# Order of loads and of the early work in a two-batch audio tower block

**Trace summary.** One profiled execution on the slowest core, in us unless ns is written; L12 is line 12 of the kernel. 1 busy time (PEld: TensorE's weight loads), 2 busy tenths in 40 slices (PEclk: granted clock), 3 DMA queues, 4 the chain that ended last, 5 costly groups with the idle time before them and its releaser, 6 DMA issues.

```text
span 49.5 us, 1147 instructions; the slowest of 8 cores (47.8 to 49.5 us)
## 1 busy us (share of the span) xinstructions
PE 42.0 (85%) x266; PEld 31.0 (63%) x266; DVE 31.6 (64%) x130; ACT 24.0 (49%) x67; POOL 14.9 (30%) x40
## 2 busy tenths in 40 slices
PE   0899959609999967999999999999999999959800
PEld 0343436219586726698999999999997953326400
DVE  0600460075584299999999959269978999837520
ACT  1900020394839499005989897999152023274000
POOL 1788400005639003540000700000701697830000
PEclk9999999995559999999999999999999999998555
DMA  0297999998000000000000000000000000000353
GB/s 0 56 202 161 232 294 263 259 301 253 25 0 0 0 7 13 7 0 0 0 0 0 0 0 0 0 13 0 0 0 7 0 0 7 0 0 0 136 207 134
DMA packets 2502, 3.19 MB, mean 64 GB/s; under 512 B 240, under 2 KB 1792, under 8 KB 2496
## 3 DMA queue, kind: packets, MB, share of 16 engines
q1 hardware_dynamic: 2464, 3.10, 22.3%
q0 software_dynamic: 32, 0.02, 0.8%
HBM read 2.53 MB, written 0.59 MB: 63 GB/s over the span
## 4 chain that ended last, share of the span: by engine, by line
PE 53%; DMA 13%; issue 10%; POOL 6%; DVE 4%; SPq 4%; ACT 3%; POOLq 0%; DVEq 0%; ACTq 0%
PE psum L874 13%; DMA w_raw<-w_qkv_dram 13%; PE psum L856 7%; PE psum L815 5%; PE psum L921 5%; PE psum L891 4%; PE psum L946 3%; PE psum L899 3%; PE psum L940 3%; PE psum L909 3%; POOL rstd L319 2%; PE psum L881 2%; PE psum L830 2%; PE psum L804 2%; DVE result L652 1%
## 5 line engine op out<-in xcount | busy, mean ns | idle before, releaser
L946 PE MATMUL psum<-warm 128*128 128x512 bf16 x32 | 10.0, 436 | 1.4 <-DVE warm L489 1.4
L874 PE MATMUL psum<-w_hi,yt 128*128 128x416 f32 x18 | 5.7, 369 | 0.4 <-DVE yt L556 0.4
L231 POOL TENSOR_TENSOR q_norm<-q_exp,q_rsum 128x288 f32<-128x288 f32 x2 | 1.9, 956 | 12.0 <-DVE q_rsum L579 12.0
L946 PEld LDWEIGHTS psum<-warm 128*128 128x128 bf16 x32 | 3.0, 107 | 3.9 <-issue 2.1
L921 PE MATMUL psum<-mix,q_ch 97*128 97x224 f32 (+1 forms) x24 | 5.1, 356 | 0.0
L314 POOL TENSOR_TENSOR rstd<-var,minus_half 128x1 f32<-128x1 f32 x6 | 3.2, 543 | 5.5 <-DVE var L537 5.4
L815 PE MATMUL psum<-x_tok,seg_pt 128*128 128x193 f32 x12 | 3.4, 418 | 1.5 <-ACT seg_pt L348 1.5
L921 PEld LDWEIGHTS psum<-mix,q_ch 97*128 97x128 f32 (+1 forms) x24 | 4.3, 189 | 0.3 <-issue 0.3
L874 PE MATMUL psum<-w_lo,yt 128*128 128x416 f32 x12 | 4.2, 352 | 0.0
L874 PEld LDWEIGHTS psum<-w_hi,yt 128*128 128x128 f32 x18 | 3.4, 187 | 1.2 <-issue 1.2
L815 PEld LDWEIGHTS psum<-x_tok,seg_pt 128*128 128x128 f32 x12 | 2.6, 237 | 2.2 <-issue 2.0
(11 more groups left out here) (101 smaller groups left out, 98.2 us busy)
## 6 DMA issues: line engine op xcount, KB each, us to landing
w_raw<-w_qkv_dram SPq DMA_DIRECT2D x2, 304.0 KB, 5.9
x_tok<-x_tok_dram SPq DMA_DIRECT2D x2, 288.0 KB, 5.9
rest_raw<-w_rest_dram SPq DMA_DIRECT2D x1, 304.0 KB, 6.3
x_ch<-x_ch_dram SPq DMA_DIRECT2D x1, 288.0 KB, 4.9
out<-result SPq DMA_DIRECT2D x1, 288.0 KB, 2.3
x_ch<-x_ch_dram SPq DMA_DIRECT2D x1, 192.0 KB, 2.6
out<-result SPq DMA_DIRECT2D x1, 192.0 KB, 1.9
wp_ext<-wp_t_dram SPq DMA_DIRECT2D x1, 168.0 KB, 6.3
```

The source lines that it names most:

```text
L231: return vec.tensor_tensor(by_head(q_norm[b][:, :, half_heads]), by_head(q_exp[b][:, :, half_heads]), q_rsum[b][:, :, g * GH:(g + 1) * GH] ...
L874: last = nc.tensor.matmul(qv_ps(b, t), yt[b][:, c, t * P:(t + 1) * P], w[:, a, 0:QVR], start=(i == 0), stop=(i == len(passes) - 1))
L946: nc.tensor.matmul(bank(free_bank)[:, 0:wide * P].rearrange("p (r c) -> p r c", c=P), still, still.unsqueeze(1).to_broadcast([P, wide, P]) ...
```

**Timings so far.**

| what | value |
|---|---|
| device time, median of 3 runs | 51.48 us (51.21 to 52.08) |
| the profiled execution | 51.03 us, span of its slowest core (core 2) 49.5 us |
| spans of the eight cores | 47.8 to 49.5 us |
| granted clock of the cores | 0.924 (core 2) to 0.994 (core 1) |
| TensorE busy | 42.0 us, 85% |
| VectorE, ScalarE, GpSimd busy | 31.6, 24.0, 14.9 us |
| chain that ended last | TensorE 53%, DMA 13%, issue 10%, GpSimd 6% |
| HBM | 2.53 MB read, 0.59 MB written by this core |

**Reference program.**

```python
scores = einsum("bnqd,bnkd->bnqk", xs, xs) / sqrt(192)
h = einsum("bnqk,bnkd->bnqd", softmax(scores), xs).reshape(B, -1, 192)
# linear attention, 12 heads of 16, on layernorm(h)
q = softmax(x @ Wq.T + bq, axis=-1)      # over the 16 channels of a head
k = softmax(x @ Wk.T + bk, axis=-2)      # over the tokens
v = x @ Wv.T + bv
h = h + (q @ (k.T @ v / 4)) @ Wp.T + bp
# fast feed-forward tree of 21 nodes, depth 11, on layernorm(h)
h = h + gelu(logits on the path taken) @ weights_out
```

**Modification.** No instruction is added, removed or altered; the orders of five queues change. The DMA queue takes x_tok of batch 0 before x_ch of batch 1 and x_tok of batch 1 before the weights. ScalarE copies the blocks and two tiles of h of batch 0 before it rounds weights, and rounds them, and copies the projected router, later. VectorE takes the three sums of batch 0 first, makes the three y of batch 0 together and `w_lo` after them. GpSimd takes its part of `w_lo` after the first three deviations. TensorE transposes the three tiles of y before it makes the values of batch 1, and projects the router between these.

```diff
@@ -238,12 +238,12 @@
 
             sp.dma_start(x_ch[0][:, 0, :, :], x_ch_in[0, :, 0]).then_inc(x_ch_first_loaded, 16)
             sp.dma_start(x_ch[0][:, 1:NT, :, :], x_ch_in[0, :, 1:NT]).then_inc(x_ch_loaded[0], 16)
+            sp.dma_start(x_tok[0][:, :, 0:D], x_tok_in[0]).then_inc(x_tok_loaded[0], 16)
             sp.dma_start(x_ch[1][:, :, :, :], x_ch_in[1]).then_inc(x_ch_loaded[1], 16)
-            sp.dma_start(x_tok[0][:, :, 0:D], x_tok_in[0]).then_inc(x_tok_loaded[0], 16)
+            sp.dma_start(x_tok[1][:, :, 0:D], x_tok_in[1]).then_inc(x_tok_loaded[1], 16)
             sp.dma_start(w_raw[:, 0, :], w_qkv_in[:, 0, :]).then_inc(w_a_loaded, 16)
             sp.dma_start(rest_raw[:, :], w_rest_in).then_inc(rest_loaded, 16)
             sp.dma_start(w_raw[:, 1, :], w_qkv_in[:, 1, :]).then_inc(w_b_loaded, 16)
-            sp.dma_start(x_tok[1][:, :, 0:D], x_tok_in[1]).then_inc(x_tok_loaded[1], 16)
             sp.dma_start(wp_nat[:, :, :], wp_nat_in).then_inc(wp_nat_loaded, 16)
             sp.dma_start(wp_ext[:, :, 0:D], wp_t_in).then_inc(wp_t_loaded, 16)
             sp.dma_start(w_out[:, :], w_out_leaf).then_inc(w_out_loaded, 16)
@@ -318,10 +318,10 @@
                 pool.wait_ge(var2_done, len(PARTS) * b + part + 1)
                 nc.gpsimd.tensor_tensor(rstd2[b][:, tiles], var2[b][:, tiles], minus_half[:, tiles], ALU.pow).then_inc(rstd2_done, 1)
 
-            second_weights_low()
             first_deviations(0, 0)
             first_deviations(0, 1)
             first_deviations(0, 2)
+            second_weights_low()
             first_deviations(1, 0)
             first_deviations(1, 1)
             first_deviations(1, 2)
@@ -425,19 +425,19 @@
 
             nc.scalar.preload_act_table(ACT.Exp)
             exponentials(0)
-            round_weights(0)
             blocks(0)
-            round_rest()
             tokens(0, 0)
+            tokens(0, 1)
             exponentials(1)
-            tokens(0, 1)
             tokens(0, 2)
             blocks(1)
+            round_weights(0)
+            tokens(1, 0)
+            round_rest()
             round_weights(1)
-            project_router()
-            tokens(1, 0)
             round_first(0, 0)
             round_second(0, 0)
+            project_router()
             tokens(1, 1)
             repeat_second(0, 0)
             round_first(0, 1)
@@ -654,13 +654,12 @@
             score_maxima(0)
             shift_scores(0)
             center_router()
-            first_weights_low()
+            segment_sums(0, 0)
+            segment_sums(0, 1)
+            segment_sums(0, 2)
             score_maxima(1)
-            segment_sums(0, 0)
             shift_scores(1)
             copy_router()
-            segment_sums(0, 1)
-            segment_sums(0, 2)
             first_statistics(0, 0)
             first_moments(0, 0)
             first_statistics(0, 1)
@@ -671,10 +670,11 @@
             first_variances(0, 1)
             first_variances(0, 2)
             normalise(0, 0)
+            normalise(0, 1)
+            normalise(0, 2)
             segment_sums(1, 0)
-            normalise(0, 1)
+            first_weights_low()
             segment_sums(1, 1)
-            normalise(0, 2)
             first_statistics(1, 0)
             segment_sums(1, 2)
             left_of_first(0, 0)
@@ -965,14 +965,14 @@
             segment_values(0, 2)
             keep_warm(COEF_BANKS[0], 2)
             transpose_exponentials(1)
-            project_router()
             keep_warm(COEF_BANKS[0], 4)
+            transpose_tile(0)
+            transpose_tile(1)
+            transpose_tile(2)
             segment_values(1, 0)
             segment_values(1, 1)
-            transpose_tile(0)
+            project_router()
             segment_values(1, 2)
-            transpose_tile(1)
-            transpose_tile(2)
             queries_and_values(0, 0)
             queries_and_values(0, 1)
             queries_and_values(0, 2)
```

**Outcome.** Slower: a run takes 8.0% more time than it did.

The changed kernel takes 56.39 us, median of 4 runs (55.12 to 57.06), beside 51.78 us, median of 4 (51.21 to 52.19), for the kernel before: 1.080 times as long, interval 1.049 to 1.111. The ratios compare undisturbed executions alone (55.12 and 55.81 us with the change), so this one is smaller than the quotient of the medians, which are of all executions in this document. The profiled execution took 55.12 us, span 53.6 us on its slowest core (core 1), against 51.03 and 49.5 us before.

A forecast was written before the change was run, and what follows sets the result against it. The start of TensorE's dense products, set by the small chain before it, was taken to bound the kernel: 51.48 us + 2.0 for a later start + 0.7 for the clock = 54.2 us, range 52.2 to 55.9.

The forecast's parts named there:

- Where the change acts: First product of queries and values to last attention product: TensorE hardly waits, so the end moves with that start, 18.85 us before.
- The queue behind the reciprocal: ScalarE's roundings and router copy, then batch 1's last values, reciprocal and remainders: some 4.2 us before the dense products, against 2.24.
- The three transposed tiles: TensorE transposes all three before batch 1's values: its first reciprocal comes at about 16.7 us, no sooner than 16.61.
- The start of batch 0: With block copies in front and x loaded first, batch 0's values begin near 9.7 us instead of 11.03.
- The clock: TensorE idles over a microsecond twice before the dense products, so a drop to 0.50 could fall on them: 0.7 us added.
- The strongest way to the other side: Batch 1's rounding and h interleave better, core 2's idle stretch goes: dense products 1 us earlier, end 50.5 us; no separate chance.

**Why the prediction was right about the direction and too low in size.**

The main cause: two of the new orders each delay the start of TensorE's dense products (queries and values), by nearly the same time. In ScalarE's queue the rounding of the rest and of the second half of the weights and the copy of the projected router stand behind h of batch 1's first tile, where before they were done while ScalarE had nothing else. From the first reciprocal of batch 1 to the first dense product it took 4.20 us instead of 2.24. With those pieces put ahead of h again it took 2.04; with them alone put behind h in the kernel before it took 4.19, and that kernel took 53.45 us beside 51.97. In TensorE's queue three transposes of y stand ahead of the products with x_tok that give h of batch 1. From the first such product of batch 0 to the first reciprocal of batch 1 it took 6.66 us instead of 4.89, and 5.06 with the products of batch 1 put first again (kernel 54.24 us, 1.056 times the one before instead of 1.080). TensorE is full from the first dense product until the attention ends, so the end moves with it. Behind these two delays the dense products also ran in part at half the clock, 1.08 us more.

- Where the change acts. It was said that the end moves with the start of the dense products. That held: on the profiled slowest cores the start moved from 18.85 to 21.90 us, the stretch to the keys grew by 1.1 us, and the span grew by 4.1.
- The queue behind the reciprocal. It was summed as 4.2 us from the durations of the instructions and measured as 4.19 to 4.61. Right.
- The three transposed tiles. It was said that they keep the first reciprocal of batch 1 where it was, 16.7 against 16.61 us, because the earlier start of batch 0 pays for them. The price was seen rightly: 6.66 us from the first product that gives h of batch 0 to that reciprocal, where the prediction had 7.0. The payment was not, and the reciprocal came at 17.71.
- The start of batch 0. This is the step that failed. With the blocks copied ahead of the rounding and x loaded first, the first product that gives h was to begin near 9.7 us. It began at 11.05 on the slowest core and at 10.37 on the median, on no core before 9.99, though on the slowest core the blocks were copied by 9.66. The runs showed TensorE's own queue in its place. The scores of batch 1, the transposes of the router and two products of zeros stand ahead of that product, and it follows the start of those scores by 1.52 to 1.55 us on every core. On the slowest core TensorE's early work ran slowly (four products of zeros took 1.89 us, on five other cores 1.04), and the scores waited 0.20 us for x of batch 1; on four other cores they waited 0.41 to 1.07 us. The missing start was worth 1.35 us on the slowest core, and 0.34 of it came back in the stretch behind it (6.66 us and not 7.0). So the dense products began at 21.90 us where 20.9 was forecast.
- The core it was read from. The 9.7 us came from core 2 of the kernel before, the slowest, where TensorE had worked off its queue by 9.48 us and stood idle for 1.55. On three other cores it was busy until that product began, at 10.96 to 11.23 us, so an earlier copy of the blocks alone had nothing to gain there. The 16.61 and 18.85 us of core 2 also held a stretch of halved clock. The median core had 16.05 and 18.30, so the reciprocal moved by 1.0 us on the median core, not by 0.1.
- The clock. It was said that the halved clock could fall on the dense products, and 0.7 us was put down. The stretch from the first dense product to the keys grew on all eight cores, from 3.98 to 5.06 us on the median one, with a granted clock of 0.50, 1.2 of 2.4 GHz, at its start on core 0. With 14 products of zeros in the gaps the stretch was 3.97 us again and the kernel took 54.84 us, 1.058 times the one before. So the drop depends on what TensorE does just before, as was said, and the term was too small by 0.4. The Trainium skill says in "TensorE: Matmul & The Clock Gate", Part 1, that "the default state is throttled, and activity releases the throttle"; the run with the zeros agrees, since only activity that nobody reads was added. One idle stretch does not settle it, though: core 5 of the kernel before stood idle for 1.32 us ahead of the same product as core 2 and kept its full clock.
- The strongest way to the other side, a kernel that interleaves better and starts its dense products 1 us earlier, did not occur. The idle stretch at 9.5 to 11 us of core 2 is gone, but two others stand later, of 1.7 and 1.0 us just ahead of the dense products.
- The order of loads. With the old order put back no core waited for x of batch 1, and the product that gives h of batch 0 began at 9.70 to 9.75 us on the three cores whose early zeros took 1.04 us, at 10.84 to 11.08 on the five where they took 1.89. So 9.7 was within reach, with both conditions met. The kernel took 55.95 us even so, 1.080 times the one before, as with the change.

In sum on the profiled slowest cores: 3.05 us for the start, of which 2.0 was forecast, and 1.1 for the clock, of which 0.7 was forecast. The two give 4.1 us, the growth of the span and of the profiled executions (51.03 to 55.12), against a forecast of 2.7. The range up to 55.9 us missed the median of 56.39. Of the four executions 55.12 and 55.81 us lie inside it and 56.97 and 57.06 above, and the sum had no term for such a spread; those before spread over 1.0 us. With the queue of ScalarE and the clock both undone the kernel took 53.21 us, 1.026 times the one before. What was left fits the three tiles, but all three undone together were not run.

**What to carry to other kernels.**

Before work is moved later in an in-order queue, ask whether that engine was idle where it stood: work done in a wait costs nothing, and the same work behind a late arrival is added to the path in full. When a move is to let a stage start sooner, look in every queue for the next thing the stage waits for, loads and earlier entries of the same queue too, and count only the time up to that. Read such a limit on several cores: the slowest one may have an idle stretch that others lack, as here. A gap opened just ahead of a dense stretch of TensorE can be paid twice, once as the gap and once at half the clock, as on all eight cores here.

**What the runs showed that was not expected.**

With the roundings, the copy of the router and its projection moved forward again, TensorE met a late load: it waited 0.29 to 1.48 us for wp_nat on seven of the eight cores. On six of them it then ran at half the clock for a while, and the first reciprocal of batch 1 came 8.0 to 9.95 us after the first product that gives h of batch 0. It came after 6.84 us on the core without the wait, and after 6.98 on the one that waited 0.92 us and kept its clock. A wait of 1.13 us for the same load stood in the kernel before, on core 5, and did not cost it the clock either.

The start of the products that give h of batch 0 varied between cores and runs: 9.99 to 11.05 us after the change, 9.70 to 11.08 with the old loads put back, 10.25 to 12.16 with the products of batch 1 put ahead of the three tiles. Before, where the rounding held the blocks back, it was 10.94 to 11.23. Wherever the blocks came first, it lay 1.5 to 1.9 us behind the start of the scores of batch 1, and two things set that start: when x of batch 1 landed, and how fast TensorE's early products ran. No edit of this case was aimed at the second.

Early in the run the granted clock reads 1.00 while products of zeros take nearly twice as long as later. Timeline and stretches of core 1 of the changed kernel:

```profile
6.39 1.89 PE L946 MATMUL psum<-warm 128*128 128x512 bf16 x4
...
14.15 1.03 PE L946 MATMUL psum<-warm 128*128 128x512 bf16 x4
```

```profile
5.00:9.00 4.00, 3.69 (x25) 2.16 (x25) 1.41 (x5) 0.37 (x2) 0.49 (x2) 1.00 0.95 228
...
14.00:16.00 2.00, 1.58 (x9) 0.60 (x7) 1.72 (x9) 1.36 (x3) 1.55 (x3) 1.00 0.00 0
```

Four equal products took 1.89 us at 6.39 and 1.03 us at 14.15, both under a granted clock of 1.00, so in the first microseconds the durations tell more than that column. The trace holds no record of the clock before 8.7 us on this core, and none before 5.1 us on core 4, where the same four products began at 5.98 and took 1.04; the column reads 1.00 where there is no record. "TensorE: Matmul & The Clock Gate" of the Trainium skill, Part 1, gives the throttled state as the default, in which a kernel's first products run. The durations fit that, and the column does not.
